# A four-batch audio tower: batch loops written out, state in slices, running semaphore counts

## The edit

All four loops are written out in Python, so that no engine branches back. The counts of a semaphore run on over a loop's batches: every wait adds what the batches before have counted (`past`, and a base in `Channel`). Between two batches of a loop each engine waits on `arrive` itself; SyncE clears the semaphores only after a loop. `h` is a slice of `h_all`, and `sx` is written to and read from a slice of `sx_all`, so five kinds of copy go. The fills at the end of a pass become shorter (4.0, 5.0, 15.5 and 5.5 us become 0.8, 0.8, 5.5 and 0.8), and the fills ahead of the first transposes of loops three and four longer (1.2 to 3.0, 2.9 to 5.0).

```diff
+PER_BATCH = dict(a0_decay=16, a0_read=16, ...)
 class Channel:
+    def begin(self, batch):
+        if batch != self.batch:
+            self.put_base, self.got_base, self.batch = self.n_put, self.n_got, batch
+        return self
     def get(self):
-        k = self.n_got
+        j = self.n_got - self.got_base
         self.n_got += 1
-        return self.slots[k % len(self.slots)], k + 1
+        return self.slots[j % len(self.slots)], self.n_got
...
+        def past(name):
+            return batch[0] * PER_BATCH.get(name, 1)
+        def batches():
+            for batch[0] in range(NIT):
+                yield batch[0]
+        def of_batch(z):
+            return z[:, batch[0] * T:(batch[0] + 1) * T, :]
-        h = sb("h", [P0, T, D])
...
-                pe.wait_ge(S(ready), 1)
+                pe.wait_ge(S(ready), past(ready) + 1)
...
-            dve.tensor_copy(h_all[:, bass.ds(it * T, T), :], h[:, :, :])
...
-            dve.drain()
-            dve.tensor_copy(sx_all[:, bass.ds(it * T, T), :], fx[:, :, :])
...
-            pe_turn(pe, A, fx, D, "f0_sx")
+            pe_turn(pe, A, of_batch(sx_all), D, None)
...
-            dve.tensor_copy(fx[:, :, :], sx_all[:, bass.ds(it * T, T), :])
-            dve.drain().then_inc(S("f0_sx"), 1)
...
-            pe_fill(pe, 1.2, 0)
+            pe_fill(pe, 3.0, 0)
             pe_turn(pe, A, xn, D, "f1_normed")
...
-            pe_fill(pe, 2.9, 0)
+            pe_fill(pe, 5.0, 0)
             pe_turn(pe, A, xn, D, "a3_normed")
...
-        def part_over(e, at, fill=None):
+        def part_over(e, loop, fill=None):
             e.drain().then_inc(arrive, 1)
             if fill:
                 pe_fill(e, *fill)
-            e.wait_ge(go, at)
+            if batch[0] < NIT - 1:
+                e.wait_ge(arrive, 4 * (batch[0] + 1))
+                e.drain()
+            elif loop < 3:
+                e.wait_ge(go, loop + 1)
+                e.drain()
...
-            with pe.Fori(0, NIT) as it:
+            for it in batches():
                 ffn1_pe(pe)
                 attn2_pe(pe)
                 ffn2_pe(pe)
-                part_over(pe, it + (2 * NIT + 1), (15.5, 1))
+                part_over(pe, 2, (5.5, 1))
...
-            with dve.Fori(0, NIT) as it:
-                dve.tensor_copy(h[:, :, :], h_all[:, bass.ds(it * T, T), :])
-                dve.drain()
+            for it in batches():
                 scan3_dve(dve)
                 ffn3_dve(dve)
-                dve.tensor_copy(h_all[:, bass.ds(it * T, T), :], h[:, :, :])
-                dve.drain().then_inc(S("h_done"), 1)
-                part_over(dve, it + (3 * NIT + 1))
+                part_over(dve, 3)
...
-            def iteration_end(engines):
-                sp.wait_ge(arrive, engines)
+            def loop_end():
+                sp.wait_ge(arrive, 4 * NIT)
```

More of the change, by code:

```diff
@@ L20 @@
+import itertools
 from contextlib import ExitStack
@@ L86 @@
 ]
+PER_BATCH = dict(
+    a0_decay=16, a0_read=16, a0_scanned=16, a0_summed=16, a2_probs=6, a2_probs_used=6, a3_bc=2, a3_conv=2,
+    a3_delta=2, a3_dl=2, a3_split=2, a3_u=2, a3_xs=2, a3_y=2, a3b_decay=16, a3b_read=16, a3b_reads_free=16,
+    a3b_scanned=16, a3b_summed=16, a3f_decay=16, a3f_read=16, a3f_reads_free=16, a3f_scanned=16, a3f_summed=16,
+    conv_pairs=2, f0_high=5, f0_mplaced=48, f0_parts=5, f0_probs_used=36, f0_stacked=2, f1_high=2, f1_mplaced=48,
+    f1_parts=2, f1_probs_used=9, f1_rotated=2, f1_stacked=2, f1e_act=22, f1e_act_used=22, f1e_hidden=22,
+    f1e_hidden_used=22, f2_prod=6, f2_summed=5, f3e_act=16, f3e_act_used=16, f3e_hidden=16, f3e_hidden_used=16,
+)
 UP1, UP3, UPX, ECOLS = 0, KT1 * 128, 2 * KT1 * 128, (2 * KT1 + NE) * 128
@@ L163, in audio_tower @@
         HALVES = (slice(0, 512), slice(512, LB))
-        channels = {}
+        channels, batch = {}, [0]
         def chan(name, slots):
@@ L238, in audio_tower @@
         tbl = sb("tbl", [P0, 64])
-        preloads = iter(range(1, 64))
+        preloads = itertools.cycle(range(1, 64))
         rl = sb("rl", [P0, T, 4])
@@ L555, in scan0_pe @@
             pe_fill(pe, 1.6, 5)
-            pe.wait_ge(S("a0_y"), 1)
+            pe.wait_ge(S("a0_y"), past("a0_y") + 1)
             Y2 = chan("a0_out", singles(0, 4))
@@ L571, in scan0_act @@
             act_table(act, ACT.Exp)
-            act.wait_ge(S("a0_dt"), 1)
+            act.wait_ge(S("a0_dt"), past("a0_dt") + 1)
             for k in range(16 * NB):
@@ L606, in scan0_dve @@
                 dve.tensor_tensor(ps, ps, A0["Bm"][:, :], ALU.mult)
-                dve.wait_ge(S("a0_decay"), k + 1)
+                dve.wait_ge(S("a0_decay"), past("a0_decay") + k + 1)
                 if k >= 2:
-                    dve.wait_ge(S("a0_read"), k - 1)
+                    dve.wait_ge(S("a0_read"), past("a0_read") + k - 1)
                 dve.drain()
@@ L771, in attend_pe @@
             pe.wait_ge(SA.free, SA.n_put - 1)
-            pe_fill(pe, 1.5, (SA.n_put - 2) % 4 * 2)
-            pe.wait_ge(S(f"{tag}_maxima"), 1)
+            pe_fill(pe, 1.5, (SA.n_put - SA.put_base - 2) % 4 * 2)
+            pe.wait_ge(S(f"{tag}_maxima"), past(f"{tag}_maxima") + 1)
             for i in range(TB):
@@ L1135, in attn1_pe @@
                         ins.then_inc(Z.full, 1)
-                    pe.wait_ge(S("a1_qT"), 1)
+                    pe.wait_ge(S("a1_qT"), past("a1_qT") + 1)
                     pe.wait_ge(G.free, G.n_put)
-                pe.wait_ge(S("a1_M"), b + 1)
+                pe.wait_ge(S("a1_M"), past("a1_M") + b + 1)
                 us, w = U.put()
@@ L1420, in ffn1_pe @@
             pe_stack(pe, "f1", 2, lambda s: None)
-            pe.wait_ge(S("f1_vtok"), 1)
+            pe.wait_ge(S("f1_vtok"), past("f1_vtok") + 1)
             attend_pe(pe, "f1", 1)
-            pe.wait_ge(S("f1_gathered"), NB)
+            pe.wait_ge(S("f1_gathered"), past("f1_gathered") + NB)
             G = chan("f1_oback", singles(0, 4))
@@ L1443, in ffn1_pe @@
             pe_fill(pe, 7.0)
-            pe.wait_ge(S("f1_xsplit"), 1)
-            pe.wait_ge(S("f1_wsplit"), 1)
+            pe.wait_ge(S("f1_xsplit"), past("f1_xsplit") + 1)
+            pe.wait_ge(S("f1_wsplit"), past("f1_wsplit") + 1)
             pe.wait_ge(ups_split, 1)
@@ L1572, in attn2_pe @@
             pe_fill(pe, 1.8, 0)
-            pe.wait_ge(S("a2_maxima"), 1)
+            pe.wait_ge(S("a2_maxima"), past("a2_maxima") + 1)
             for c in range(NC):
@@ L1766, in ffn2_dve @@
             dve.drain()
-            dve.wait_ge(S("f2_summed"), T - 1)
-            dve.tensor_tensor(h[:, :, :], h[:, :, :], xn[:, :, :], ALU.add)
+            dve.wait_ge(S("f2_summed"), past("f2_summed") + T - 1)
+            dve.tensor_tensor(of_batch(h_all), of_batch(h_all), xn[:, :, :], ALU.add)
             dve.drain()
@@ L1836, in scan3_pe @@
                     pe_fill(pe, 1.6, 0)
-                    pe.wait_ge(S("a3_y"), 1)
+                    pe.wait_ge(S("a3_y"), past("a3_y") + 1)
             pe_fill(pe, 1.6, 0)
-            pe.wait_ge(S("a3_y"), 2)
+            pe.wait_ge(S("a3_y"), past("a3_y") + 2)
             O = chan("a3_fold", singles(0, 4))
@@ L1856, in scan3_act @@
                 if di == 1:
-                    act.wait_ge(S("a3_y"), 1)
-                act.wait_ge(S("a3_bordered"), 1)
+                    act.wait_ge(S("a3_y"), past("a3_y") + 1)
+                act.wait_ge(S("a3_bordered"), past("a3_bordered") + 1)
                 for c in range(NC):
@@ L1973, in ffn3_pe @@
             pe_fill(pe, 4.0)
-            pe.wait_ge(S("f3_xsplit"), 1)
-            pe.wait_ge(S("f3_wsplit"), 1)
+            pe.wait_ge(S("f3_xsplit"), past("f3_xsplit") + 1)
+            pe.wait_ge(S("f3_wsplit"), past("f3_wsplit") + 1)
             experts_pe(pe, "f3e", NE, UPX, None, selbn, "f3_w2", "f3_b2")
@@ L2033, in _ @@
                 sx_pe(pe)
-                part_over(pe, it + 1, (4.0,))
-            with pe.Fori(0, NIT) as it:
+                part_over(pe, 0, (0.8,))
+            for it in batches():
                 ffn0_pe(pe)
                 attn1_pe(pe)
-                part_over(pe, it + (NIT + 1), (5.0,))
-            with pe.Fori(0, NIT) as it:
+                part_over(pe, 1, (0.8,))
+            for it in batches():
                 ffn1_pe(pe)
@@ L2042, in _ @@
                 ffn2_pe(pe)
-                part_over(pe, it + (2 * NIT + 1), (15.5, 1))
-            with pe.Fori(0, NIT) as it:
+                part_over(pe, 2, (5.5, 1))
+            for it in batches():
                 scan3_pe(pe)
                 ffn3_pe(pe)
-                part_over(pe, it + (3 * NIT + 1), (5.5, 0))
+                part_over(pe, 3, (0.8, 0))
         @block.scalar
@@ L2056, in _ @@
             act.wait_ge(consts_ready, 1)
-            with act.Fori(0, NIT) as it:
+            for it in batches():
                 conv_act(act)
@@ L2061, in _ @@
                 sx_act(act)
-                part_over(act, it + 1)
-            with act.Fori(0, NIT) as it:
+                part_over(act, 0)
```

(80 more changed lines are left out.)

244 lines of the change are left out of this document (122 added, 122 removed).

## The computation

```python
h = L0_tok(x)                          # dilated convolution, 4 x 743 x 64
h = h + L0_attn(_layernorm(h))         # selective scan, 16 states
h = h + L0_ffn(_layernorm(h))          # causal attention of 4 experts, gates
h = h + L1_attn(_layernorm(h))         # linear attention, mlp
h = h + L1_ffn(_layernorm(h))          # rotary causal attention, top-2 experts
h = h + L2_attn(_layernorm(h))         # softmax attention
h = h + L2_ffn(_layernorm(h))          # decision tree, 255 nodes
h = h + L3_attn(_layernorm(h))         # selective scan in two directions
h = h + L3_ffn(_layernorm(h))          # top-2 of 8 experts
return h
```

## Where the time went without the edit

| what | value |
|---|---|
| median of 3 runs | 3541.51 us |
| profiled execution, own time | 3533.28 us |
| profiled execution, span | 3531.2 us |
| granted TensorE clock, mean | 0.899 |
| PE busy | 3074.5 us (87%) |
| DVE busy | 1971.1 us (56%) |
| ACT busy | 1164.5 us (33%) |
| instruction loads, queue q8 | 203 packets, 3.33 MB |
| SyncE waiting for the ends of a pass (L2186) | 1982.1 us in 12 waits |
| first statistics (2087.69) to the last multiply of the norm's outputs (2091.36) after a pass of the third loop | 3.67 us |
| fill of 49 matmuls after the branch of a pass of the fourth loop | 4.52 us |

### Profiler output for the unedited kernel

How to read it: one execution, slowest core, us unless ns; L and a number is a source line. 1 busy time by engine, 2 the same in 40 slices (tenths; PEclk the granted TensorE clock), 3 DMA queues, 4 the chain that set the end, 5 groups by cost and what they waited for, 6 DMA issues and landing times.

```text
span 3531.2 us, 60787 instructions
## 1 busy us (share of the span) xinstructions
PE 3074.5 (87%) x25424; PEld 2107.9 (60%) x25424; DVE 1971.1 (56%) x3380; ACT 1164.5 (33%) x1832; POOL 591.7 (17%) x327
## 2 busy tenths in 40 slices
PE   7888668889879889889989998998999888888888
PEld 4555345656656656676467556646756565665756
DVE  5666882482372473454356355435634867767486
ACT  3333215225225224332022113202211535445353
POOL 3222710000000000000500230050013423314042
PEclk9999769869779769889989999898999999999999
DMA  3000010000000000000000000000000000000000
GB/s 128 5 4 0 0 47 3 2 2 1 2 2 1 2 1 2 1 1 1 0 2 1 1 1 1 1 0 2 1 1 1 1 4 1 1 4 1 4 1 3
DMA packets 11110, 21.16 MB, mean 6 GB/s; under 512 B 9449, under 2 KB 9689, under 8 KB 9945
## 3 DMA queue, kind: packets, MB, share of 16 engines
q1 hardware_dynamic: 10840, 17.29, 1.3%
HBM read 16.17 MB, written 0.76 MB: 5 GB/s over the span
## 4 chain that ended last, share of the span: by engine, by line
PE 47%; DVE 27%; DVEq 10%; ACT 5%; issue 5%; PEldq 2%; ACTq 1%; DMA 1%; PEld 1%; POOLq 0%; POOL 0%; SPq 0%
PE psum L353 12%; DVE mx L853 6%; PE psum L1715 5%; PE psum L1716 5%; DVEq L1945 4%; PE psum L373 4%; DVE SCB L1946 4%; PE psum L795 3%; PE psum L810 3%; PE psum L392 3%; DVEq L610 2%; DVE SCB L611 2%; ACT FB L380 2%; PE psum L1348 2%; PE psum L364 1%
## 5 line engine op out<-in xcount | busy, mean ns | idle before, releaser
L353 PE MATMUL psum<-identb 128*128 128x128 bf16 x13684 | 888.9, 232 | 39.8 <-DVE mx L853 14.3
L353 PEld LDWEIGHTS psum<-identb 128*128 128x128 bf16 x13684 | 863.8, 105 | 83.2 <-issue 49.3
L1778 POOL TENSOR_TENSOR FB<-FB 124x2048 f32<-124x2048 f32 (+4 forms) x60 | 111.6, 1861 | 2013.9 <-DVEq L1764 2007.1
L1905 POOL TENSOR_TENSOR SCB<-SCB,FB 128x744 f32<-128x744 f32 x128 | 226.0, 1766 | 550.4 <-DVE SCB L1946 534.5
L339 ACT ACT_TABLE_LOAD x120 | 154.0, 1283 | 412.1 <-SPq L2187 407.3
L853 DVE TENSOR_REDUCE mx<-psum 124x2 f32<-124x248 f32 (+2 forms) x360 | 243.9, 751 | 15.1 <-PE psum L765 14.9
L840 ACT ACTIVATE SCB<-psum 124x744 f32<-124x744 f32 x360 | 212.5, 652 | 91.0 <-PE psum L798 77.1
L762 PE MATMUL psum<-FB 96*124 96x124 bf16 (+2 forms) x720 | 195.4, 374 | 39.9 <-DVE mx L853 28.9
L1946 DVE TENSOR_TENSOR_SCAN SCB<-SCB,psum 128x743 f32<-128x743 f32 x128 | 217.8, 1701 | 9.4
L373 PE MATMUL psum<-FB,weights 64*128 64x372 f32 (+5 forms) x432 | 181.1, 564 | 38.2 <-ACTq L382 19.9
L1831 PE MATMUL psum<-SCB,weights 128*128 128x372 f32 x512 | 192.9, 500 | 15.1 <-POOL SCB L1905 15.1
(11 more groups left out here) (376 smaller groups left out, 4816.4 us busy)
## 6 DMA issues: line engine op xcount, KB each, us to landing
weights<-pack_dram SPq DMA_DIRECT2D x3, 1497.0 KB, 17.9
tree_w<-selectors_dram SPq DMA_DIRECT2D x1, 2048.0 KB, 10.7
tree_w<-w2s_dram SPq DMA_DIRECT2D x1, 2048.0 KB
tree_w<-w2s_dram SPq DMA_DIRECT2D x1, 2032.0 KB
tree_w<-ups_dram SPq DMA_DIRECT2D x1, 1920.0 KB, 11.0
vtok<-x_dram SPq DMA_DIRECT2D x8, 186.0 KB
tree_w<-selectors_dram SPq DMA_DIRECT2D x1, 960.0 KB, 6.2
weights<-pack_dram SPq DMA_DIRECT2D x1, 790.0 KB, 4.3
```

Of the source, the lines that this page charges most:

```text
L353: pe.matmul(PS[:, bank, 384:512], identb[:, :], identb[:, :], start=True, stop=True)
L1905: pool.tensor_tensor(RC[k % 2], RS[k % 2], CS[k % 2], ALU.mult).then_inc(S(f"a3{dn}_read"), 1)
```

## Expected

The prediction saw no engine as the bound at pass ends, where TensorE waits; 81 us between batches plus 2 us at each of three whole-loop ends made 87 us, so 3541.5 - 87 is about 3455 us, range 3434 to 3485.

## Timing with the edit

The kernel now needs 2.8% less time.

The kernel after takes 3436.78 us (median of four, 3427.07 to 3455.27), against 3539.82 us before: a ratio of 0.9717, 95% interval 0.9667 to 0.9767, or 100 us less (82 to 118). The profiled execution took 3444.70 us (its span is 3442.7 us); that is 88.6 us less than the profiled one before (3533.28 us).

What follows compares the result with a forecast made beforehand.

Steps and rivals of the forecast that it cites:

- its 87 us: Whole forecast saving at pass ends: 81 us at twelve ends between batches plus 2 us at each of three whole-loop ends.
- Nothing changes inside a pass: Inside passes only the numbers that waits compare with change, so the layers' 3.5 ms stay.
- In the gaps TensorE waits through copies, SyncE's round, branch and norm, and no engine is the bound: At the sixteen pass ends TensorE waits through state copies, SyncE's round, the branch back and the first norm; no engine bounds.
- The twelve ends between batches bring 81 us: Ends between two batches lose 5.0, 9.2, 5.8 and 7.0 us in loops one to four, three times each.
- 0.7 us for the meeting: Estimated time left between last addition and first transpose at ends between batches in loops one and two.
- The norm stays, and the longer fill may end after it: Between batches of loops three and four: norm 3.67 us, meeting 0.5, fill overrun 1; about 5.2 us remain.
- Three ends of whole loops bring 6 us: At three ends of whole loops SyncE's round stays but copies go, counted as 2 us each.
- The written-out code could wait for its loads: Written-out passes: up to 609 more instruction-load packets, 670 us, a fifth seen, giving 3589 us; given little, slower overall 0.03.

## Review

### Why the time fell, and why the prediction held

The main cause is that the passes now start sooner: from the last addition of a pass to the first transposition of the next, fifteen gaps added up to 142.4 us before and 54.7 us after, and these 87.7 us are nearly all of the 88.6 us between the two profiled executions. The same sum, read in the one traced execution of every other kernel, goes with the measured gain:

| kernel | fifteen gaps, us | less than before, us | gain by the ratio, us |
|---|---|---|---|
| before, new fill lengths alone | 124.6 | 17.8 | 12 (4 to 19) |
| before, loops written out alone | 107.0 | 35.4 | 30 (19 to 41) |
| after, old fill lengths back | 106.7 | 35.7 | 41 (29 to 53) |
| before, both together | 76.5 | 65.9 | 63 (53 to 73) |
| after, SyncE's round back | 64.1 | 78.3 | 62 (47 to 77) |
| after, the state's copies back | 61.4 | 81.0 | 62 (48 to 75) |
| after | 54.7 | 87.7 | 100 (82 to 118) |

In five of seven the gaps lie inside the interval of the measured gain, in the other two 1 and 6 us above it.

The prediction had 3455 us in a range of 3434 to 3485; measured are 3436.78 us, near its lower end, with a ratio of 0.9717 (0.9667 to 0.9767). That its 87 us meet the 87.7 us of the gaps is in part luck: it had 9 us too much at the inner ends and 10 too little at the ends of whole loops, and the changes inside the passes, which it put at nothing, cancelled in the profiled pair.

- *Nothing changes inside a pass.* Right only as a sum. Loop one became 22 us longer inside, the first pass of loop two 15 us longer, loop three 29 us shorter. Loop one met 107 us of low granted clock instead of 41, and in the traced stretch steps of the scan took up to 4.58 us instead of 2.61. Executions of the kernel after lie between 3427 us (mean granted clock 0.905) and 3455 us (0.893), a spread of more than a quarter of the gain that goes with the clock. The prediction gave the clock inside the layers no place.
- *In the gaps TensorE waits through copies, SyncE's round, branch and norm, and no engine is the bound.* Only in part. At the ends that were read TensorE's own fills came last: in loop two VectorE had the next input at 1215.13 us, and TensorE left its fill at 1216.57 and then stood 3.48 us behind its branch. The forecast took each gap whole from the trace, so its sum did not depend on which wait filled it.
- *The twelve ends between batches bring 81 us.* They brought 72.1. Loops two, three and four were right to 2 us each; loop one was forecast from the largest of its three gaps (5.65 us; the others are 3.32 and 4.94), and 0.7 us for the meeting should have been 1.16.
- *The norm stays, and the longer fill may end after it.* Right: in loop three the norm is ready at 2050.17 and the transposition starts at 2051.65, 1.5 us later where 1 us was allowed, with 51 fill matmuls at 91 ns each between the meeting and it. The gap is 5.4 us, 5.2 were forecast.
- *Three ends of whole loops bring 6 us.* They brought 15.6, 11.3 of it at one end, where copies of 0.36 us had taken 3.5 and 7.45 us beside GpSimd's work; the pass behind it became 15 us longer, so that nothing was gained there (gap and pass together 293.2 us before, 296.7 after). Neither was foreseen.
- *The written-out code could wait for its loads* (3589 us). It does not: with the loops written out alone the kernel took 3501.5 us, ratio 0.9915 (0.9883 to 0.9947), and the kernel after loads 190 packets of instructions against 203. The opposite holds. The looped kernel paused behind the branch back of its three longer loops: at an end of loop two VectorE's first copy came 3.63 us after the last with nothing to wait for, and 0.45 us after it once the loops were written out; TensorE's first transposition came 3.48 us after its fill, and 0.08 us after it once they were written out. Two or three instruction loads began in each of the nine gaps between batches of these loops, none in the three of loop one, and one at most in any gap with the loops written out alone. The Trainium skill ("Runtime: NRT & Kernel Launch", section "Instruction fetch mechanics") says that prefetch is sequential and that a taken branch out of the loaded blocks has to fetch its target first; the trace agrees for VectorE and TensorE, with these numbers.

The forecast did not say which part of the change would carry the gain, and the runs show that no part does alone. Written-out loops alone brought 30 us, the new fill lengths alone 12 us (0.9966), both together 63 us (0.9821), everything with the old fills 41 us (0.9884), and everything 100 us. At an end, branch, fill, SyncE's round and copies lie side by side on different engines, and taking one away uncovers the next. The direct meeting and the slices are worth the rest: about 37 us by the ratios, uncertain by 20, and 22 us by the gaps (76.5 to 54.7). With SyncE's round put back alone, and with the state's copies put back alone, the ratio was 0.9824; the gaps account for only 9 and 7 us of that, and the share of each stays open.

### What to carry to other kernels

Measure a change of synchronisation as a gap, from the last needed work of one stage to the first work of the next on the path, and list for it what each engine is doing there; the gain of a single step is the distance to the second-latest of them. When a wait is removed, the idle-time filler that had covered it has to be cut with it, or it becomes the new wait. TensorE's granted clock in a stage differs between kernels that do the same work there, and between executions of one kernel (mean 0.893 to 0.905 here), so a difference of 1% wants the low-clock time of each stage beside it before it is put down to an edit.

### What the runs showed of the hardware that was not expected

- In the first pass of loop two GpSimd's long operations hold VectorE: a cast of 0.55 us took 10.17 us beside a GpSimd operation of 10.44 us, and ended 0.41 us after it. The Trainium skill ("Trainium Architecture — The Big Picture", section "What this means for kernel authors") says that the two share a port pair under an exclusive lock; the trace agrees. Not every pair of operations collides: in the scan of loop one, VectorE's scans of 1.70 us, which read PSUM, kept their length beside GpSimd's multiplications of 1.76 us.
- A branch back cost VectorE and TensorE about 3 us in the three longer loops, but in loop one VectorE's first operation came 1.02 us after the work before it, and ScalarE showed no such pause in loops two to four: at an end of loop three its table load came 2.7 us ahead of VectorE's first copy (2084.57 against 2087.25 us), with the same round behind both. The length of the body goes with it: VectorE paused behind passes of 361 to 533 traced instructions and not behind those of about 150 in loop one, and ScalarE, with 65 to 253, paused in no loop. At what length the pause sets in is open.
- The same scan in loop one ran at 2.4 GHz in the traced execution of one kernel and for 17 us at 1.2 GHz in that of the other, with the same instructions in it and before it but for the fills, the copies and the timing of the pass end. What decided the level was not found.
